# Side taps of the two depthwise branches on ScalarE and GpSimd in a vision-tower kernel

**Profiler page.** How to read it: one execution, slowest core, us unless ns; L and a number is a source line. 1 busy time by engine, 2 the same in 40 slices (tenths; PEclk the granted TensorE clock), 3 DMA queues, 4 the chain that set the end, 5 groups by cost and what they waited for, 6 DMA issues and landing times.

```text
span 76.8 us, 1437 instructions; the slowest of 8 cores (75.5 to 76.8 us)
## 1 busy us (share of the span) xinstructions
PE 69.6 (91%) x542; PEld 52.3 (68%) x542; DVE 39.6 (52%) x146; ACT 28.8 (37%) x69; POOL 12.5 (16%) x34
## 2 busy tenths in 40 slices
PE   3999969999899989899996999898988999999980
PEld 3855746798568879696884856686457953787750
DVE  1037030997909749593983489744753740430230
ACT  1602214334335056010246655968137793300000
POOL 6508358710050050000000000000410000000000
PEclk9999999999999999999999999999999999999999
DMA  0899899999999979989999820000000000001001
GB/s 2 223 197 201 236 317 319 320 290 231 304 278 243 208 168 208 240 200 247 403 421 336 264 120 4 0 0 0 9 0 0 0 0 0 9 0 51 0 0 61
DMA packets 3772, 11.73 MB, mean 153 GB/s; under 512 B 669, under 2 KB 2709, under 8 KB 3541
## 3 DMA queue, kind: packets, MB, share of 16 engines
q1 hardware_dynamic: 3478, 11.53, 55.8%
q10 hardware_dynamic: 288, 0.12, 0.6%
HBM read 11.44 MB, written 0.22 MB: 152 GB/s over the span
## 4 chain that ended last, share of the span: by engine, by line
PE 65%; DVE 10%; DMA 9%; ACT 8%; issue 3%; SPq 2%; DVEq 0%
PE PSUM L384 60%; DMA W1K<-w1k 9%; DVE ST L963 2%; ACT P L802 2%; ACT L784 2%; PE PSUM L684 2%; DVE MX L1036 1%; PE PSUM L584 1%; SPq L355 1%; SPq L354 1%; DVE P L1039 1%; ACT KV L811 1%; PE PSUM L599 1%; DVE SD L865 1%; DVE H L1055 1%
## 5 line engine op out<-in xcount | busy, mean ns | idle before, releaser
L384 PE MATMUL PSUM<-WARM 128*128 128x256 f32 x40 | 11.8, 443 | 1.2 <-DVE WARM L860 1.2
L384 PEld LDWEIGHTS PSUM<-WARM 128*128 128x128 f32 x40 | 8.7, 226 | 3.6 <-DVE WARM L860 1.2
L384 PE MATMUL PSUM<-LINED,DG 128*128 128x144 f32 (+2 forms) x60 | 9.1, 303 | 0.6 <-DVE LINED L951 0.4
L384 PEld LDWEIGHTS PSUM<-LINED,DG 128*128 128x128 f32 x60 | 8.4, 189 | 1.2 <-issue 1.2
L384 PE MATMUL PSUM<-X,WE 128*128 128x196 f32 (+1 forms) x48 | 6.9, 335 | 0.0
L1156 POOL TENSOR_SCALAR_AFFINE_SELECT DG<-V 128x1024 f32<-128x1024 f32 x4 | 4.4, 1091 | 15.2 <-DVE TL L905 5.6
L384 PEld LDWEIGHTS PSUM<-X,WE 128*128 128x128 f32 (+1 forms) x48 | 5.6, 163 | 1.3 <-issue 0.8
L865 DVE TENSOR_TENSOR SD<-W1K 128x192 f32<-128x192 f32 x6 | 2.7, 488 | 6.4 <-DMA W1K<-w1k 6.4
L1201 POOL TENSOR_TENSOR H2B<-H,BC 128x192 f32<-128x192 f32 x2 | 1.2, 587 | 27.0 <-DVE H L1055 27.0
L877 DVE SCALAR_TENSOR_TENSOR OLG<-LINED,V,OLG 128x196 f32<-128x196 f32 (+2 forms) x8 | 3.3, 407 | 3.5 <-ACT LINED L734 3.5
L384 PE MATMUL PSUM<-X2T,MW 96*128 96x180 f32 x24 | 4.2, 321 | 0.5 <-ACT X2T L845 0.5
(11 more groups left out here) (158 smaller groups left out, 114.1 us busy)
## 6 DMA issues: line engine op xcount, KB each, us to landing
A<-a SPq DMA_DIRECT2D x2, 2880.0 KB, 32.2
MW<-mw SPq DMA_DIRECT2D x2, 576.0 KB, 18.4
PW<-pww SPq DMA_DIRECT2D x2, 448.0 KB, 8.3
X<-x SPq DMA_DIRECT2D x3, 196.0 KB, 5.5
W1K<-w1k SPq DMA_DIRECT2D x3, 192.0 KB, 4.5
WE<-plw SPq DMA_DIRECT2D x3, 192.0 KB, 7.5
BC<-bcw SPq DMA_DIRECT2D x1, 384.0 KB, 9.9
WQK<-wqk SPq DMA_DIRECT2D x1, 288.0 KB, 10.4
```

The source lines that it names most:

```text
L384: return nc.tensor.matmul(out, lhsT, rhs, start=start, stop=stop)
```

**Old kernel.**

| | before |
|---|---|
| time, median of 3 (lowest to highest) | 78.87 us (78.35 to 79.39) |
| profiled execution: its time, its span | 78.6 us, 76.8 us |
| PE busy | 69.6 us, 91% of the span |
| DVE busy | 39.6 us, 52% |
| ACT busy | 28.8 us, 37% |
| POOL busy | 12.5 us, 16% |
| granted TensorE clock, mean | 1.000 on every core |
| chain that ended last | PE 65%, DVE 10%, DMA 9%, ACT 8% |

**Task.**

```python
loc = dwconv(gelu(conv(x, pl_w, pl_b, stride=16)), pl_dw, pl_pw, pl_pwb)
g = gelu(conv(wavelet_packet(x), pg_w1, pg_b1))
g = gelu(dwconv(g, pg_dw, pg_pw, pg_pwb))
glob = conv(g, pg_w2, pg_b2)
gate = 0.5 * (tanh(alpha) + 1)
h = (1 - gate) * loc + gate * glob
h = relu(dwconv(h, f1_dw, f1_pw, f1_pwb))
h = relu(dwconv(h, f2_dw, f2_pw, f2_pwb))
h = dwconv(loc + h, f3_dw, f3_pw, f3_pwb)      # then layer norm over 192 channels
...
```

**Change tried.** Each A branch makes 6 of its 8 shifted taps on DVE, now all into one accumulator; the last two are made by scaled copies of the whole tile on ScalarE (`SIDE_G`, `SIDE_L`), which GpSimd adds, shifted, to the tile of the middle tap. Of the mixed tile TensorE makes 4 taps, DVE 3, and the last is a copy on ScalarE and an addition on GpSimd. The sum of the mixed parts stands on DVE after the third tap of loc instead of after the fourth. GpSimd's small operations for the gate and its memsets are put in another order, some memsets go to DVE. The two bias products of f3 stand before the diagonal taps of f2 and f3, not before those of f1 and after those of f3.

```diff
@@ -112,6 +112,8 @@
+        SIDE = sb("PT", NU * NPR * 128)
+        SIDE_G, SIDE_M, SIDE_L = (tuple(SIDE[:, i * 2 * (CP + LINE):(i + 1) * 2 * (CP + LINE)] for i in at) for at in ((0, 1), (2,), (3, 4)))
         LINED = sb("LINED", 6 * 2 * (CP + LINE))
@@ -342,8 +345,9 @@
-        branch_taps = 8 + 1
-        mixed_on_pe = NSH - 2
+        on_sides = NSH - 2
+        branch_taps = on_sides + 1
+        mixed_on_pe, mixed_side_tap = NSH - 4, NSH - 1
         p_taps = 8 + 1
@@ -521,8 +525,8 @@
                     pe.wait_ge(ld_pw[2 + l], 16)
-                if l == 0:
-                    mm(t3[0], ONES[0:1, :], BF3[0:1, :], True, False)
+                if l > 0:
+                    mm(t3[l - 1], ONES[0:1, :], BF3[0:1, :], True, False)
                 pe.wait_ge(dg_ready, l + 2)
@@ -536,7 +540,7 @@
             wa, wb = weights("f3")
-            mm(t3[1], ONES[0:1, :], BF3[0:1, :], True, False)
+            pe.wait_ge(warm, 4)
             pe.wait_ge(tap, layer_taps[2])
@@ -727,7 +731,7 @@
             act.dma_start(V[:, :], vec).then_inc(ld_vec, 16)
-            act.wait_ge(warm, 1)
+            act.wait_ge(warm, 2)
             nc.scalar.activation(DEV[:, 3 * NU + 1:3 * NU + 2], WARM[:, 0:1], ACT.Gelu)
@@ -740,11 +744,14 @@
             act.wait_ge(lines_ready, 1)
-            for j, (src, dst, bias, f) in enumerate(((GG, TG, "bias_g", "dw_g"), (GM, OM, "bias_mixed", "dw_mixed"),
-                                                     (GL, TL, "bias_loc", "dw_loc"))):
+            for j, (src, dst, bias, f, sides) in enumerate(((GG, TG, "bias_g", "dw_g", SIDE_G), (GM, OM, "bias_mixed", "dw_mixed", SIDE_M),
+                                                            (GL, TL, "bias_loc", "dw_loc", SIDE_L))):
                 embedded(j, src, bias)
                 act.wait_ge(gelu_ready, j + 1)
                 nc.scalar.activation(dst[:, 0:ROW_COLS], src[:, 0:ROW_COLS], ACT.Copy, scale=v(f)).then_inc(mid_ready, 1)
+                for n, side in enumerate(sides):
+                    nc.scalar.activation(side[:, 0:ROW_COLS], src[:, 0:ROW_COLS], ACT.Copy,
+                                         scale=v(f, 1 + NSH - len(sides) + n)).then_inc(side_ready, 1)
             for j, (dst, n, bias) in enumerate(((G2A, CA, "pgb_A"), (G2P, CP, "pgb_P"))):
@@ -858,6 +865,9 @@
             nc.vector.memset(WARM[:, :], 0.0).then_inc(warm, 1)
+            nc.vector.memset(EPSC[:, :], EPS).then_inc(warm, 1)
+            nc.vector.memset(in_halves(TAPA[2][:, :])[:, :, CP:], 0.0).then_inc(warm, 1)
+            nc.vector.memset(TAPP[2][:, CP:], 0.0).then_inc(warm, 1)
             for c in range(CIN):
@@ -880,7 +890,7 @@
                 dve.wait_ge(dwm_done, 1)
-                dve.wait_ge(mixed_tap, NSH - mixed_on_pe)
+                dve.wait_ge(mixed_side, 1)
                 nc.vector.tensor_tensor(in_halves(TM[:, :]), in_halves(PSUM[:, DWM_BANK, 0:CA]), padded(OM[:, :]), ALU.add).then_inc(tm_ready, 1)
@@ -890,17 +900,16 @@
                                                op0=ALU.mult, op1=ALU.add).then_inc(made, 1)
-            def depthwise_a(src, dst, odd, f, before, middle, between):
-                for j in range(NSH):
+            def depthwise_a(src, dst, odd, f, before, sides, between):
+                for j in range(on_sides):
                     if j == between:
                         mixed_sum()
-                    if j == 1:
-                        dve.wait_ge(mid_ready, middle)
-                    if j > 1:
-                        dve.wait_ge(tap, before + j - 1)
-                    line_tap((odd, dst)[j % 2], src, f, j).then_inc(tap, 1)
-                dve.wait_ge(tap, before + NSH)
+                    if j > 0:
+                        dve.wait_ge(tap, before + j)
+                    line_tap(odd, src, f, j).then_inc(tap, 1)
+                dve.wait_ge(tap, before + on_sides)
+                dve.wait_ge(side_added, sides)
                 rows = slice(0, ROW_COLS)
@@ -917,16 +926,16 @@
             dve.wait_ge(gelu_ready, 1)
-            depthwise_a(GG[:, :], TG[:, :], OG[:, :], "dw_g", 0, 1, None)
+            depthwise_a(GG[:, :], TG[:, :], OG[:, :], "dw_g", 0, 2, None)
             dve.wait_ge(mid_ready, 2)
-            for n, j in enumerate(range(mixed_on_pe, NSH)):
+            for n, j in enumerate(range(mixed_on_pe, mixed_side_tap)):
                 if n > 0:
                     dve.wait_ge(mixed_tap, n)
                 line_tap(OM[:, :], GM[:, :], "dw_mixed", j).then_inc(mixed_tap, 1)
             dve.wait_ge(gelu_ready, 3)
-            depthwise_a(GL[:, :], TL[:, :], OL[:, :], "dw_loc", branch_taps, 3, 4)
+            depthwise_a(GL[:, :], TL[:, :], OL[:, :], "dw_loc", branch_taps, 4, 3)
             dve.wait_ge(gate_step, 7)
@@ -1144,9 +1153,6 @@
             gp.memset(OLG[:, :], 0.0).then_inc(lines_ready, 1)
-            gp.memset(EPSC[:, :], EPS)
-            gp.memset(in_halves(TAPA[2][:, :])[:, :, CP:], 0.0)
-            gp.memset(TAPP[2][:, CP:], 0.0)
             gp.memset(ODDS[:, :], 0.0)
@@ -1163,33 +1169,48 @@
             diagonal(1, "f1_A")
+            p0, q0, r0 = VEC["plb_A"][0], VEC["b2_A"][0], VEC["f2b_A"][0]
+            gp.tensor_tensor(TH[:, 10:12], V[:, p0:p0 + 2], V[:, r0:r0 + 2], ALU.add).then_inc(gate_step, 1)
+            gp.tensor_scalar(TH[:, 12:14], V[:, r0:r0 + 2], -1.0, None, ALU.mult).then_inc(gate_step, 1)
+            gp.wait_ge(tanh_done, 1)
+            gp.tensor_scalar(TH[:, 2:4], TH[:, 0:2], 1.0, 0.5, ALU.add, ALU.mult).then_inc(gate_step, 1)
             gp.memset(HIDT[:, :, :, 0:NP * P0], 0.0)
             gp.memset(HIDT[:, :, :, NP * P1:], 0.0)
-            gp.memset(HX[:, :, :], 0.0)
+            gp.wait_ge(gate_step, 3)
+            gp.tensor_scalar(TH[:, 4:6], TH[:, 2:4], -1.0, 1.0, ALU.mult, ALU.add).then_inc(gate_step, 1)
+            gp.tensor_tensor(TH[:, 6:8], TH[:, 2:4], V[:, q0:q0 + 2], ALU.mult).then_inc(gate_step, 1)
             gp.memset(TOK[:, :], 1.0)
+            gp.wait_ge(gate_step, 5)
+            gp.tensor_tensor(TH[:, 0:2], TH[:, 4:6], V[:, p0:p0 + 2], ALU.mult).then_inc(gate_step, 1)
             for r in range(2):
                 gp.wait_ge(kv_ones, r + 1)
                 gp.memset(KV[image_rows(r), :, r:NH:2, DH:DH + 1], 1.0).then_inc(kv_ones, 1)
             gp.wait_ge(kv_ones, 3)
-            gp.sem_inc(pads, 1)
-            steps = [0]
-            def step(ins):
-                steps[0] += 1
-                ins.then_inc(gate_step, 1)
-                gp.wait_ge(gate_step, steps[0])
-            gp.wait_ge(tanh_done, 1)
-            p0, q0, r0 = VEC["plb_A"][0], VEC["b2_A"][0], VEC["f2b_A"][0]
-            step(gp.tensor_scalar(TH[:, 2:4], TH[:, 0:2], 1.0, 0.5, ALU.add, ALU.mult))
-            step(gp.tensor_scalar(TH[:, 4:6], TH[:, 2:4], -1.0, 1.0, ALU.mult, ALU.add))
-            step(gp.tensor_tensor(TH[:, 6:8], TH[:, 2:4], V[:, q0:q0 + 2], ALU.mult))
-            step(gp.tensor_tensor(TH[:, 0:2], TH[:, 4:6], V[:, p0:p0 + 2], ALU.mult))
-            step(gp.tensor_tensor(TH[:, 8:10], TH[:, 0:2], TH[:, 6:8], ALU.add))
-            step(gp.tensor_tensor(TH[:, 10:12], V[:, p0:p0 + 2], V[:, r0:r0 + 2], ALU.add))
-            step(gp.tensor_scalar(TH[:, 12:14], V[:, r0:r0 + 2], -1.0, None, ALU.mult))
+            gp.wait_ge(gate_step, 6)
+            gp.tensor_tensor(TH[:, 8:10], TH[:, 0:2], TH[:, 6:8], ALU.add).then_inc(gate_step, 1)
+            def side_taps(acc, sides, before, ready, f_from):
+                for n, side in enumerate(sides):
+                    dy, dx = SHIFTS[f_from + n]
+                    gp.wait_ge(side_ready, ready + n)
+                    if n > 0:
+                        gp.wait_ge(side_added, before + n)
+                    out = rows_between(acc, dy, dx, False)
+                    gp.tensor_tensor(out, out, rows_between(side, dy, dx, True), ALU.add).then_inc(side_added, 1)
+            gp.wait_ge(mid_ready, 1)
+            side_taps(TG[:, :], SIDE_G, 0, 1, on_sides)
+            gp.memset(HX[:, :, :], 0.0).then_inc(pads, 1)
+            gp.wait_ge(mixed_tap, mixed_side_tap - mixed_on_pe)
+            gp.wait_ge(side_ready, 3)
+            dy, dx = SHIFTS[mixed_side_tap]
+            out = rows_between(OM[:, :], dy, dx, False)
+            gp.tensor_tensor(out, out, rows_between(SIDE_M[0], dy, dx, True), ALU.add).then_inc(mixed_side, 1)
+            gp.wait_ge(mid_ready, 3)
+            side_taps(TL[:, :], SIDE_L, 2, 4, on_sides)
             gp.wait_ge(tap, 2 * branch_taps)
```

More of the change, by code:

```diff
@@ L139, in vit_tower @@
         P = sb("P", NU * NH * ROWS)[:, :].rearrange("p (u h j) -> p u h j", u=NU, h=NH)
-        PT = sb("PT", NU * NPR * 128)[:, :].rearrange("p (u a i) -> p u a i", u=NU, a=NPR)
+        PT = SIDE[:, :].rearrange("p (u a i) -> p u a i", u=NU, a=NPR)
         OTOK, OT = sb("OTOK", NU * D), sb("OT", NU * 2 * 128, HD)
@@ L174, in vit_tower @@
         mid_ready, mixed_tap = sem("mid_ready"), sem("mixed_tap")
```

(1 more changed line is left out.)

**Outcome.** Change in run time: +4.2%.

The changed kernel takes 81.77 us, the median of 6 runs (81.42 to 82.01), against 78.85 us before (78.35 to 79.66, 6 runs): a ratio of 1.042, 95% interval 1.035 to 1.049. It is slower by 2.9 us.

What follows compares the result with a forecast made beforehand. The prediction took TensorE (91% busy, full clock) to bound the kernel. Its terms, 0.2 us from the branches + 0.45 at f3 - 0.1 given back before f2 and f3, some 0.55 us, gave 78.3 us, range 77.4 to 79.1.

Steps and rivals of the forecast that it cites:

- the bias products: At f3, TAPA's products begin near 35.37 instead of 35.81: gain 0.45 us; moved before f2 and f3, some 0.1 us comes back.
- the rest of TensorE's 0.6 us becomes idle time: In the branches, two taps fewer on TensorE save 0.6 us; beyond what an earlier TM brings (about 0.2 us), TensorE waits.
- GpSimd's additions "hidden" beside DVE's taps: Before TM, GpSimd's addition of some 0.59 us ends near 18.4, hidden; side taps too, beside 2.5 us of chained DVE taps.
- forecast gain of 0.15 to 0.2 us: In the branches, DVE has fewer taps, so TM begins about 0.15 to 0.2 us earlier than 19.14 us.
- The rival that the prediction named: Up to TM, twelve chained DVE taps each 0.15 us longer beside GpSimd: 1.8 us more, 80.1 us; slower by over 2%: 0.05.
- Putting the taps of a branch in one accumulator: In the branches, each DVE tap waits for the one before, 0.41 us a tap, six in 2.5 us; TM still earlier.

**Why the prediction was wrong.**

**The main cause.** The prediction gave 78.3 us and called 2% either way unlikely; the kernel took 81.77. Of the 2.9 us, most is TensorE's clock. On 20 of 48 core executions the granted clock fell to 0.50 (1.2 GHz) for some 6.8 us (seen in the trace of one, and the mean clock of the others, 0.955 to 0.957, is the same), after TensorE had idled 1.36 us before the products of the mixed sum TM. Those cores had spans of 79.55 us against 76.6 for the others, and each run had one. With only dummy products put into that idle time, the kernel took 78.89 and 79.44 us with no such core. With two dummy products in place of the two taps taken off TensorE (idle 0.69 us) it took 78.61 us, 0.6% above the kernel before. The kernel before, with nothing of the change but four clears on DVE that held TM back until TensorE had idled 1.69 us at the same place, took 84.28 us against 78.24, and about 4 of these 6 us are the clock's.

What is left at the full clock adds up: TM comes 0.68 us later and the bias products give back 0.28, together 0.40 us, and the changed kernel with the two dummy products stands 0.37 us above the one before.

The Trainium skill, page "TensorE: Matmul & The Clock Gate", section "What's actually happening", describes a gate with two levels, 1.2 and 2.4 GHz, set by how busy TensorE has been; the granted clock in the traces, 0.50 or 1.00, agrees. The same section says that the gate's measurement is "free-running" and doesn't start anew with a kernel. That would fit the cores of one execution, which have the same 1.36 us of idle time and yet differ in their clock (core 1 fell, core 0 did not); no run here tests it.

**The step that carries most of the loss: "the rest of TensorE's 0.6 us becomes idle time", priced at nothing.** The prediction saw that the work taken off TensorE would turn into waiting, and it took the full clock of the kernel before as given: no term or rival of it had the clock in it. By its own numbers the wait would have been about 0.5 us (0.12 before, 0.57 of taps taken away, 0.2 won back by an earlier TM). That much was indeed free: with GpSimd's additions left out TensorE idled 0.47 us and every core kept the full clock. But the wait came out at 1.36 us, 0.57 from the taps taken away and 0.68 from a TM that came later instead of earlier, and at that length it cost the clock. Either part alone left the clock full (idle 0.69 us with the late TM and the taps' work kept on TensorE, 0.47 us with the taps taken away and no additions); the two together did not.

**The step that made the wait so long: GpSimd's additions "hidden" beside DVE's taps.** They did end in time themselves, but they made DVE's taps longer: 0.78 us for a tap beside one, 0.42 without; the six g taps took 3.22 us, and 2.62 with the additions left out. TM began 6.31 us after the first g tap, with the additions left out 5.41, in the kernel before 5.63. So the additions cost 0.90 us and turned the forecast gain of 0.15 to 0.2 us into a loss of 0.68. The rival that the prediction named, GpSimd and DVE slowing each other, was the right one in kind but had 1.8 us on twelve taps, twice the measured 0.90, and no clock behind it. Its 80.1 us is still short of 81.77. Alone, the slower taps would not have reached 2%, as the 0.37 us at the full clock shows.

The Trainium skill, page "SBUF — State Buffer", section "Who interferes with whom", says that a DVE instruction with two SBUF inputs contends with a GpSimd instruction that reads SBUF, and not with one that only writes it. The trace agrees: 0.78 us beside an addition, 0.41 us beside GpSimd's clear of HX.

**What was right.** Putting the taps of a branch in one accumulator, so that each waits for the one before, did not make TM late: with the additions left out the six g taps took 2.62 us (2.5 reckoned) and TM came 0.22 us before its old place (0.15 to 0.2 reckoned). That one execution took 77.83 us. With two accumulators and the additions in place TM came only 0.12 us earlier than in the changed kernel.

**The bias products** were reckoned at 0.35 us of gain; the stage from f1's input to the layer norm took 13.16 us instead of 13.44, a gain of 0.28. At f3 the full 0.46 came, 0.25 went back ahead of f2 and f3, and f1 gained 0.07. In the total, with the bias products moved alone, the ratio was 1.003 (0.997 to 1.008), so it does not show there.

**What to carry to other kernels.**

Work taken off TensorE that doesn't bring its next input forward need not be neutral: here it lengthened an idle stretch, and the granted clock fell. Look up the longest idle stretch that a change leaves, and either fill it or keep the work. The kernel before has a helper for this, `keep_clock`, which puts dummy products on TensorE at several other places; before TM, where TensorE waited 0.12 us, it has none. When elementwise additions are moved to GpSimd beside a busy DVE chain, count the DVE instructions that begin beside them at their longer time, here 0.5 to 0.8 us instead of 0.42. Read the clock of every core, not that of the median: the slowest core sets the time, so what befell 4 in 10 cores was paid in every one of the six runs.

**What the runs showed of the hardware.**

Idle stretches of 1.24 and 1.36 us of TensorE before TM let the granted clock fall to half on some cores (8 of 16 and 20 of 48 core executions), one of 1.69 us on 29 of 48, on most of them for about ten microseconds instead of seven. With 0.69 us it fell on none of 80, with 0.47 us on none of 26. The fall came late: on core 1 TensorE had been at work again from 20.50 us, and the clock was still 1.00 in the window up to 22. Cores with the same work and the same idle time in one execution differed.

DVE taps that began beside a GpSimd addition were slowed (0.47 to 0.78 us; one already under way when the addition began took 0.42), those beside a GpSimd clear were not (0.41 us). GpSimd's additions of 168 columns took 0.55 to 0.66 us there, those of 192 columns for H2B 0.59 elsewhere.
